# Language-model tower: pair-interleaved activations, a turn by TensorE, maxima by TensorE and an earlier gate selection

**Trace summary.** How to read it: one execution, slowest core, us unless ns; L and a number is a source line. 1 busy time by engine, 2 the same in 40 slices (tenths; PEclk the granted TensorE clock), 3 DMA queues, 4 the chain that set the end, 5 groups by cost and what they waited for, 6 DMA issues and landing times. The chain is left out here.

```text
span 1534.6 us, 34143 instructions
## 1 busy us (share of the span) xinstructions
PE 1256.1 (82%) x12768; PEld 835.7 (54%) x12768; DVE 950.4 (62%) x1807; ACT 892.6 (58%) x1530; POOL 565.0 (37%) x613
## 2 busy tenths in 40 slices
PE   0230295997749999999999999998999999999997
PEld 0130283446627777777777777786344444444443
DVE  1275323983346666666666666675677777777774
ACT  1010002760027777777777777776777777777775
POOL 5647201882011222222222222212455555554543
PEclk9999997998869999999999999999999999999999
DMA  3611221001100000000000000000000000000000
GB/s 56 125 36 24 63 84 34 1 0 59 42 1 2 2 2 0 0 0 0 0 0 0 0 0 0 0 3 2 1 11 7 6 11 5 9 7 5 11 5 11
DMA packets 55694, 23.98 MB, mean 16 GB/s; under 512 B 37945, under 2 KB 53727, under 8 KB 55583
## 3 DMA queue, kind: packets, MB, share of 16 engines
q1 hardware_dynamic: 52355, 19.92, 5.7%
q0 software_dynamic: 3200, 3.28, 1.0%
q10 hardware_dynamic: 84, 0.01, 0.0%
HBM read 19.06 MB, written 4.12 MB: 15 GB/s over the span
## 5 line engine op out<-in xcount | busy, mean ns | idle before, releaser
L1429 ACT ACTIVATE m_G<-m_PH,B1S,SC 128x400 f32<-128x400 f32 x512 | 309.2, 689 | 70.4 <-PE m_PH L1472 70.4
L1015 ACT ACTIVATE a_AT<-a_PS,SC 100x800 f32<-100x800 f32 x256 | 237.3, 927 | 27.7 <-PE a_PS L1062 23.8
L1062 PE MATMUL a_PS<-a_TS,a_H 128*64 128x200 f16 (+1 forms) x2048 | 199.2, 250 | 0.0
L1062 PE MATMUL a_PS<-a_TS,a_L 128*64 128x200 f16 (+1 forms) x2048 | 198.9, 249 | 0.0
L843 DVE TENSOR_TENSOR a_TS<-a_PTT,a_TS 64x400 f16<-64x400 f32 x256 | 146.5, 572 | 83.1 <-ACT a_TS L994 78.3
L1150 PE MATMUL a_PO<-a_AT,a_U 100*64 100x200 f32 x2048 | 196.1, 332 | 0.0
L1487 PE MATMUL m_PY<-m_G,W2S 128*64 128x400 f32 x1024 | 194.6, 502 | 0.0
L1391 POOL TENSOR_TENSOR m_ACC<-m_ACC,m_YW 128x400 f32<-128x400 f32 x112 | 115.6, 1032 | 158.6 <-DVE m_YW L1330 158.6
L994 ACT CAST a_TS<-a_PTT 64x400 f16<-64x400 f32 x256 | 124.2, 485 | 83.5 <-PE a_PTT L1062 79.3
L1471 PE MATMUL m_PH<-m_H,W1S 128*128 128x400 f16 x512 | 171.7, 335 | 0.1
L1472 PE MATMUL m_PH<-m_L,W1S 128*128 128x400 f16 x512 | 170.8, 334 | 0.0
(11 more groups left out here) (211 smaller groups left out, 2334.1 us busy)
## 6 DMA issues: line engine op xcount, KB each, us to landing
T<-kernels_dram SPq DMA_DIRECT2D x32, 312.5 KB
out_dram<-m_OUT SPq DMA_DIRECT2D x16, 200.0 KB
X<-in_L_tok_item_emb_dram,IDX POOLq DMA_INDIRECT x100, 2.6
W1N<-in_L_ffn_W_dram SPq DMA_DIRECT2D x2, 512.0 KB
POS<-in_L_tok_pos_emb_dram SPq DMA_DIRECT2D x2, 350.0 KB
turn_dram<-X SPq DMA_DIRECT2D x1, 672.0 KB
X<-turn_dram SPq DMA_DIRECT2D x1, 672.0 KB
W1R<-in_L_ffn_W_dram SPq DMA_DIRECT2D x1, 512.0 KB
```

The source lines that it names most:

```text
L1015: nc.scalar.activation(AT[k][:], PS[k % 2][0:S, :, 0:NC], ACT.Tanh, scale=SC[0:S, 0:1]).then_inc(sem("a_tanh"), 1)
L1062: last = nc.tensor.matmul(out[lo:hi], w[:, lo:hi], x, **flags)
L1429: nc.scalar.activation(G[e % 2][:, k, c, :], PH[i][:, 0:NC], ACT.Gelu, bias=B1S[:, e, c:c + 1], scale=SC[:, 2:3]).then_inc(sem("m_gelu"), 1)
```

**Timings so far.**

| | us |
|---|---|
| median of 3 runs | 1535.79 (1534.66 to 1535.84) |
| the profiled execution, its own time | 1536.4 |
| its span in the profile | 1534.6 |
| TensorE (PE) busy | 1256.1, 82% |
| VectorE (DVE) busy | 950.4, 62% |
| ScalarE (ACT) busy | 892.6, 58% |
| GpSimd (POOL) busy | 565.0, 37% |
| mean granted TensorE clock, of 1 | 0.976 |
| line 466, first convolution matmul of a channel, both layers | 256 instructions, 78.7 busy |

**Reference program.**

```python
x = ln(item_emb[ids] + pos_emb)                       # (64, 200, 64)
for l in range(2):
    f = rfft(x, axis=1, norm='ortho')
    y = irfft(f * w[l], n=200, axis=1, norm='ortho')  # a circular convolution over the 200 positions, per channel
    x = ln(y + x, fln_w[l], fln_b[l])
    h = gelu(x @ d1_w[l] + d1_b[l]) @ d2_w[l] + d2_b[l]   # 64 -> 256 -> 64
    x = ln(h + x, iln_w[l], iln_b[l])
h = x
h = h + attention(layernorm(h))       # 8 heads, sigmoid of the scores in place of softmax, relu at the end
# the experts: the two best of 8 by a softmax router, each 64 -> 256 -> 64 with gelu
xt = layernorm(h); logits = xt @ Wr + br
top_p, top_idx = top_k(softmax(logits), 2)
out = sum over the two of weights * expert(layernorm(xt))
h = h + out
```

**Patch.**

- `X` keeps its memory, but up to the second convolution it is read and written as batch, channel, half: for one channel the two halves of a sequence are neighbours (8 bytes), and the next sequence is 512 bytes on. Before, the 128 tiles of one channel lay 256 bytes apart.
- The gathers land in `Z`. The last step of the token normalisation writes its result twice: partitions 96 to 127 (for the 28 tiles to be turned) and partitions 0 to 99 in the new order.
- The 28 tiles are turned by 64 TensorE transposes for positions 0 to 63 and 64 for positions 64 to 99, each followed by four copies out of PSUM, shared by VectorE and ScalarE. The store to DRAM, the load from it and the DMAs of the last four positions are gone.
- The maxima of four weight arrays over the partitions are taken with a transpose, a reduction, and a matmul with ones in place of GpSimd's all-reduce, which stood between the 49th and the 50th gather.
- In the expert stage, the normalised tokens, their transpose, the router's logits and the first two parts of the gate selection come one expert's step earlier, the exponent too; the third part stays at the last expert.

```diff
...
-        X = sb(ctx, "X", [P, TILES, HID])
+        XC = sb(ctx, "X", [P, BATCH, HID, 2])
+        X = XC[:].rearrange("p b h u -> p (b h u)").rearrange("p (t h) -> p t h", h=HID)
         EYE = sb(ctx, "EYE", [P, P])
...
         ECEN, ESQ = ([sb(ctx, f"m_{n}_{i}", [S, GT, HID]) for i in range(2)] for n in ("CEN", "SQ"))
-        EXN = [sb(ctx, f"m_XN_{i}", [S, GT, 2, HID]) for i in range(2)]
+        EXM = sb(ctx, "m_XN", [P, HID * (S - HID)])
+        EXN = [EXM[0:S, i * 2 * GT * HID:(i + 1) * 2 * GT * HID].rearrange("s (t d h) -> s t d h", d=2, h=HID) for i in range(2)]
+        TAIL = EXM[P - 32:P, :].rearrange("p (h t) -> p h t", h=HID)
         EH2, EL2 = ([sb(ctx, f"m_{n}_{i}", [P, 2, NC], F16) for i in range(2)] for n in ("H2", "L2"))
+        Z = sb(ctx, "Z", [P, TILES, HID])
         zs = ctx.enter_context(ExitStack())
...
             MXP = sb(st, "MXP", [P, 4])
+            ONES = sb(st, "ONES", [4, P])
+            MROW = sb(st, "MROW", [4, 1])
+            MDIAG = sb(st, "MDIAG", [4, 4])
             INV = sb(st, "INV", [P, 4])
-            KP = pb(st, "KP", [HID, LAYERS, 512])
-            TP = pb(st, "TP", [HID, 3, HEADS, HID])
             AP_ = pb(st, "AP_", [P, HEADS, HID])
             BP_ = pb(st, "BP_", [P, HEADS, HID])
-            B1P = pb(st, "B1P", [P, EXPERTS, 2])
+            PB = pb(st, "PB", [P, 512])
+            B1P = PB[:, 0:2 * EXPERTS].rearrange("p (e c) -> p e c", c=2)
+            MXT = PB[0:4, 128:128 + P]
+            MXB = PB[:, 256:260]
+            with ExitStack() as early:
+                KP = pb(early, "KP", [HID, LAYERS, 512])
+                TP = pb(early, "TP", [HID, 3, HEADS, HID])
+            TURN = pb(st, "TURN", [HID, HID, 32])
             LOADS = {}
...
             AT_ONCE = 4
-            MAX_AT = 3 * NT
+            MAX_AT = 3
             NSTEPS = len(STEPS)
-            TURNED = STEPS[-1][0]
+            EARLY = 4
+            assert STEPS[EARLY][0] == HID
             ROOTS = 3
             NEWTON = 3 + 3 * ROOTS
-            SUM, CEN, SQ = ([sb(st, f"n_{n}{i}", shape) for i in range(2)] for n, shape in
-                            (("SUM", [P, NT]), ("CEN", [P, NT, HID]), ("SQ", [P, NT, HID])))
+            SUM, CEN = ([sb(st, f"n_{n}{i}", shape) for i in range(2)] for n, shape in
+                        (("SUM", [P, NT]), ("CEN", [P, NT, HID])))
+            SQ = [Z[:, S:S + NT, :], sb(st, "n_SQ1", [P, NT, HID])[:]]
             SS, RS, RT = (sb(st, f"n_{n}", [P, NT]) for n in ("SS", "RS", "RT"))
...
-            def turn_tokens(eng, half):
-                eng.wait_ge(sem("n_norm"), NSTEPS)
-                for token in range(TURNED + half, S, 2):
-                    eng.dma_start(X[token:token + 1, S:TILES, :], X[S:TILES, token, :]).then_inc(sem("turned"), 16)
+            QH = HID // 4
+            rows = slice(P - 32, P)
+            def turn_out(copy, part, q):
+                own, src = ((slice(0, HID), slice(0, HID)), (slice(HID, S), slice(0, S - HID)))[part]
+                copy(XC[own, S // 2:, q * QH:(q + 1) * QH, :],
+                     TURN[src, q * QH:(q + 1) * QH, 4:].rearrange("s h (b u) -> s b h u", u=2)
+                     ).then_inc(sem(f"turn_copied{q % 2}"), 1)
...
-                most = slice(0, TURNED)
-                sp.wait_ge(sem("n_norm"), NSTEPS - 1)
-                sp.dma_start(turn_dram[:, most, :], X[S:TILES, most, :]).then_inc(sem("put"), 16)
-                sp.wait_ge(sem("put"), 16)
-                sp.dma_start(X[most, S:TILES, :], turn_dram[:, most, :].rearrange("t s h -> s t h")).then_inc(sem("turned"), 16)
-                turn_tokens(sp, 0)
-                sp.wait_ge(sem("turned"), 16 * (1 + S - TURNED))
             n_small = LOADS["small"]
...
                     nc.gpsimd.indirect_dma_start(
-                        X[:, t, :], None, emb, bass.IndirectOffsetOnAxis(ap=IDX[:, t:t + 1], axis=0)
+                        Z[:, t, :], None, emb, bass.IndirectOffsetOnAxis(ap=IDX[:, t:t + 1], axis=0)
                     ).then_inc(sem(f"gathered{t // GT}"), 16)
-                    if t == MAX_AT:
-                        pool.wait_ge(sem("maxima"), 4)
-                        nc.gpsimd.partition_all_reduce(MX[:], MXP[:], P, RMAX).then_inc(sem("max_all"), 1)
             @block.scalar
             def _(act):
+                def turn_act(part):
+                    for q in (1, 3):
+                        act.wait_ge(sem("turned"), 4 * part + q + 1)
+                        turn_out(nc.scalar.copy, part, q)
...
                                          scale=HID ** -0.5).then_inc(sem("n_sq"), 1)
-                turn_tokens(act, 1)
+                    if g == EARLY + 1:
+                        turn_act(0)
+                turn_act(1)
...
                 last.then_inc(sem("b1_done"), 1)
+                pe.wait_ge(sem("maxima"), 4)
+                nc.tensor.transpose(MXT, MXP[:], EYE[:]).then_inc(sem("max_turned"), 1)
+                pe.wait_ge(sem("max_diag"), 1)
+                nc.tensor.matmul(MXB, ONES[:], MDIAG[:], start=True, stop=True).then_inc(sem("max_all"), 1)
+                for part, steps in enumerate((EARLY, NSTEPS)):
+                    pe.wait_ge(sem("n_tail"), steps)
+                    for q in range(4):
+                        if part:
+                            pe.wait_ge(sem(f"turn_copied{q % 2}"), q // 2 + 1)
+                        for h in range(q * QH, (q + 1) * QH):
+                            if part:
+                                last = nc.tensor.transpose(TURN[0:S - HID, h, :], TAIL[:, h, :], EYE[rows, rows])
+                            else:
+                                last = nc.tensor.transpose(TURN[:, h, :], Z[rows, 0:HID, h], EYE[rows, rows])
+                        last.then_inc(sem("turned"), 1)
...
                 nc.vector.memset(D1Z[:], 0.0).then_inc(sem("cleared"), 1)
+                nc.vector.memset(ONES[:], 1.0)
                 for tile, value in ((NHALF, -0.5), (EPS_T, EPS_TOK), (EPS_L, EPS_LN)):
...
                         dve.wait_ge(sem(f"gathered{part}"), 16 * min(GT, S - part * GT))
-                    xg = X[:, t:t + n, :]
+                    xg = Z[:, t:t + n, :]
                     dve.wait_ge(sem("pos_filled"), g + 1)
...
                         chain(v.scalar_tensor_tensor(rs, rt, 1.5, rs, ALU.add, ALU.mult))
-                    v.tensor_tensor(X[:, t:t + n, :], CEN[b][:, 0:n], rs.unsqueeze(2).broadcast_to([P, n, HID]),
+                    tail = Z[rows, t:t + n, :] if g < EARLY else TAIL[:, :, t - HID:t - HID + n].rearrange("p h t -> p t h")
+                    v.tensor_tensor(tail, CEN[b][rows, 0:n], rs[rows].unsqueeze(2).broadcast_to([32, n, HID]),
+                                    ALU.mult).then_inc(sem("n_tail"), 1)
+                    v.tensor_tensor(XC[0:S, t // 2:(t + n) // 2, :, :].rearrange("p b h u -> p b u h"),
+                                    CEN[b][0:S, 0:n].rearrange("p (b u) h -> p b u h", u=2),
+                                    rs[0:S].rearrange("p (b u) -> p b u", u=2).unsqueeze(3).broadcast_to([S, n // 2, 2, HID]),
                                     ALU.mult).then_inc(sem("n_norm"), 1)
+                def turn_dve(part):
+                    for q in (0, 2):
+                        dve.wait_ge(sem("turned"), 4 * part + q + 1)
+                        turn_out(nc.vector.tensor_copy, part, q)
...
                     nc.vector.reduce_max(MXP[:, i:i + 1], w, AX_X, apply_absolute_value=True).then_inc(sem("maxima"), 1)
-                for g in range(2, MAX_AT // NT):
+                dve.wait_ge(sem("max_turned"), 1)
+                link(nc.vector.reduce_max(MROW[:], MXT, AX_X))
+                nc.vector.tensor_scalar(MDIAG[:], EYE[0:4, 0:4], MROW[:], None, ALU.mult).then_inc(sem("max_diag"), 1)
+                for g in range(2, MAX_AT):
                     tokens(g)
                 dve.wait_ge(sem("max_all"), 1)
-                link(nc.vector.tensor_scalar(MX[:], MX[:], 1e-30, None, ALU.max))
+                link(nc.vector.tensor_scalar(MX[:], MXB, 1e-30, None, ALU.max))
...
                 nc.vector.tensor_scalar(BSUM[:], BSUM[:], 0.5, None, ALU.mult)
-                for g in range(MAX_AT // NT, NSTEPS):
+                for g in range(MAX_AT, NSTEPS):
                     tokens(g)
-        Z = sb(zs, "Z", [P, TILES, HID])
+                    if g == EARLY + 1:
+                        turn_dve(0)
+                turn_dve(1)
         for l in range(LAYERS):
...
                             h = g * CH + c
-                            xh = X[0:S, :, h]
-                            swap = xh.rearrange("s (b u) -> s b u", u=2)[:, :, ::-1]
+                            xh = XC[0:S, :, h, :]
+                            swap = xh[:, :, ::-1]
                             yp = YP[b][:, c, :]
...
                         pool.wait_ge(sem("f_rs1"), gb + g + 1)
-                        nc.gpsimd.tensor_tensor(X[0:S, ds(g * GT, GT), :], CEN[b][:, 1],
```

(24 more changed lines are left out.)

**After the run.** The kernel now needs 5.5% less time.

The changed kernel takes 1449.63 us (median of 4 runs, 1449.19 to 1450.9) against 1535.22 us before (4 runs), a ratio of 0.9445 with a 95% interval of 0.9429 to 0.9462. The profiled span fell from 1534.6 to 1447.6 us. The forecast was 1452.

What follows compares the result with a forecast made beforehand. Three stretches were taken to set the end: preparation up to the first convolution, two TensorE-bound convolutions, and the expert stage with TensorE nearly full. Gains of 20 + 48 + 16 = 84 us gave 1452 us, range 1432 to 1482.

Steps and rivals of the forecast that it cites:

- 24 us for each convolution: Two convolutions bound by TensorE: reading the two halves as neighbours saves 24 us in each, 48 us together.
- That pairs of words would be enough: Convolutions: neighbouring halves bring most of the factor from 1.7 ns to under 0.95 ns a column.
- The filters: Convolutions: some waits for filters, whose loads must come nearly twice as fast, within the about 32 us.
- The forecast of 32 us for a convolution: Convolutions: 256 matmuls, 56 us before, take about 32 us, some waits for filters included.
- The experts' 16 us: Expert stage: one step's lead removes nearly all of TensorE's 18.7 us of gate-weight waits in 15 groups; 16 us.
- the preparation: 20 us counted: Up to the first convolution: 51 gathers move up by 23 us, VectorE writes each normalised step twice; 20 us gained.
- The forecast's own price, 1.2 us for 16 positions: Preparation: VectorE's writing of each normalised step twice costs 1.2 us more for 16 tokens.
- The turn itself: Preparation, last normalisation to first matmul: 6.8 us before; half runs early, the rest estimated at about the same.
- the total of 84 us: Whole kernel: gains of 20 (preparation), 48 (convolutions) and 16 us (experts), giving 1452 us.

**Why the prediction was right in its total, and where two of its terms were not.**

**The main cause.** 49 of the 87 us come from the two convolutions, because each matmul now reads the two halves of a sequence as neighbours. With the same layout in memory but the halves read apart again, the kernel took 1498.67 us (one run) instead of 1449.63, and two matmuls (instructions; an fp32 matmul is two of them) started every 0.44 us instead of 0.22. The forecast argued from the rate of contiguous fp32 columns in the experts (under 0.95 ns a column against 1.7) and counted 24 us for each convolution; it was 24.5 and 24.6. That pairs of words would be enough was the risky part of it, and single words 512 bytes apart were indeed as slow as 256 bytes apart. The page "SBUF — State Buffer" of the Trainium skill, in the section on the DMA port swizzle, says that consecutive accesses to one 16-byte line run at full bandwidth from two hits a line on. The trace agrees, with 110 ns for 128 columns read two by two and 218 ns one by one.

**The clock takes part of the convolution's gain back.** At the steady rate the 256 matmuls of a convolution would take 28 us; the stretch from the first matmul to the feed-forward sum takes 33. The second convolution shows why, in busy times by stretch (from:to, length, PE, PEld, DVE, ACT and POOL busy with instructions, granted clock, DMA share, GB/s):

```profile
309.00:313.00 4.00, 3.95 (x19) 3.98 (x20) 0.21 (x1) 0.00 (x0) 0.00 (x0) 0.50 0.02 6
...
316.00:320.00 4.00, 4.00 (x39) 4.00 (x38) 2.51 (x3) 0.00 (x0) 0.00 (x0) 1.00 0.50 157
```

TensorE had been idle for 6.3 us, the granted clock is 0.50 (1.2 GHz) at first, and 19 matmuls are recorded in 4 us; at 1.00 it is 39. Before the change the same low clock made no difference, since the reads were as slow as that anyway (the same stretches of the second convolution of the kernel before):

```profile
355.00:359.00 4.00, 3.89 (x18) 3.92 (x19) 0.09 (x1) 0.00 (x0) 0.00 (x0) 0.50 0.02 4
359.00:363.00 4.00, 4.00 (x20) 3.38 (x19) 1.53 (x2) 0.00 (x0) 0.00 (x0) 1.00 0.27 80
```

18 matmuls at 0.50, 20 at 1.00, and two start every 0.44 us in both. The slow phase lasts 6.3 us in the second convolution (309.05 to 315.36 us), so about 3 us are lost there. The first convolution has the same 0.43 us distance for its first 6.8 us, though its granted clock reads 1.00 in this trace. The kernel with only the order of the expert stage put back runs the same instructions up to there, and its trace does show the low clock. Two matmuls start every 0.43 us from 167.84 to 173.05 us and every 0.22 us from then on, and the clock reads 0.50 up to 173 us:

```profile
168.00:172.00 4.00, 4.00 (x20) 4.00 (x21) 0.42 (x1) 0.00 (x0) 0.00 (x0) 0.50 0.01 4
...
174.00:176.00 2.00, 2.00 (x20) 2.00 (x19) 1.12 (x2) 0.00 (x0) 0.00 (x0) 1.00 0.33 99
```

So the low clock is the likely cause in the first convolution too, and the reading of 1.00 there does not fit the distances beside it. The filters, of which the forecast feared some waits, kept up: over 320 to 340 us TensorE was busy all of the time. The forecast of 32 us for a convolution thus came out by some luck: what it left over the 28 us was meant for filters, and the clock used it up.

**The experts' 16 us: right.** The forecast took them from 18.7 us of TensorE's waits for the gate weights in 15 groups, with a little left over. The stage became 16.1 us shorter, and with its old order put back the kernel took 15.1 us more and the wait of 18.8 us returned.

**Step that failed, the preparation: 20 us counted, 13.0 measured.** The forecast saw that all gathers after GpSimd's stop would move up by 23 us and that VectorE would write each step twice, and took off 3 us for both. The first gather behind the stop did move up by 23.2 us (94.82 to 71.59), but from it to the last one took 75.8 us instead of 70.9, for a reason that stays open, so the last gather moved up by 18.4 us (165.75 to 147.34). The last normalisation moved up by only about 10, as VectorE became the limit: it waited 21.5 us for gathers before and not at all after, and had 12.1 us more work (busy for 63.4 us before and 75.5 after, from 75 us to the first convolution). Of this the second write is 9.5 us in eight instructions. The forecast's own price, 1.2 us for 16 positions, makes 7.5 us of 100 positions, more than the 3 us it took off; and into the tile with the turned order 16 positions cost 1.95 us (1.22 into `Z`). In a kernel that leaves the second write out, so that 28 tiles come out wrong, the first convolution matmul came 7.7 us earlier and the time was 1440.09 us. The turn itself, expected to cost as much as the DMAs' 6.8 us, took 4.5 (from 163.84, the end of the last write for it, to 168.37), which gave 2.3 us back.

**Term that was missing: 7.6 us at the start of the feed-forward block.** The forecast priced the all-reduce at its own 1.24 us and the stop ahead of it. It also made GpSimd's next arithmetic start late, although over 70 us without work lay between: 7.7 us passed after the data were ready, on the path, with all other engines waiting. With an idle all-reduce added to the changed kernel this gap was back at 7.6 us and the kernel took 1457.53 us, 7.9 more. The page "GPSIMD Engine Reference" of the Trainium skill, in its section on instruction dispatch, tells of about 6 us for loading code at the first call of a freshly loaded kernel. The 6.06 us idle ahead of the added all-reduce are of that size, though no row shows what filled them. Whether the 7.6 us on the way back are also a load of code stays open, as no row here shows one.

So the total of 84 us met the measured 86 because a term too large by 7 and a missing one of 7.6 cancelled: the forecast foresaw neither, so this closeness is luck. The pairs' effect and the experts' 16 us are not.

**What to carry to other kernels.**

For a matmul whose moving operand has to be read with a stride, look for two words that can be made neighbours: an innermost pair halved the time per column here once the slow first microseconds were over, and nothing else had to be contiguous. When a stop in one engine's feed is taken away, add up the next engine's busy time over the same stretch before counting the whole stop as gain; here VectorE had 21.5 us of waits to give and was handed 9.5 us of new writes as well. A custom cross-partition operation on GpSimd is to be priced with the late start of the engine's next arithmetic, which can lie on the path far behind it.

**What the runs showed of the hardware that was not expected.**

- A matmul with moving words read one by one has the same rate (18 to 20 in 4 us) at a granted clock of 0.50 and 1.00; with words read in pairs it is 19 and 39. A kernel that is slow by its reads hides the slow clock, and shows it once the reads are mended. Only the loads of the filters told of it before: in the second convolution a pair of loads took 0.48 us at 0.50 and 0.40 us at 1.00.
- The granted clock of a trace seems able to miss a slow phase: with the same instructions up to there, the start of the first convolution read 1.00 in one trace and 0.50 in another, and two matmuls started every 0.43 us in both.
- One all-reduce on GpSimd costs 6.06 us of idle time ahead of it and 7.6 us ahead of the next arithmetic, though 76 us of nothing but issued gathers and 57 us without work lie in between (49.5 us of these until the data were ready).
- 64 fp32 transposes of 32x36 by TensorE took 3.60 us, and four copies of 36x448 from PSUM, shared by two engines, ended 4.2 us after the first transpose began. With the first 64 positions turned before, that took the place of a store, a load and four small DMAs, of which 6.8 us lay behind the last normalisation.
